# Low parts of six gate weights: from a VectorE subtraction to a ScalarE negative and an accumulating DMA

## The diff under test

ScalarE, behind each rounding of a gate weight, also writes the staged slice times -1 into the low part's place in fp32r, so that it holds minus the rounded part. GpSimd then issues a DMA that reads the slice again from memory and adds it there. The six VectorE subtractions go. GpSimd issues the first two of these DMAs ahead of its first step, the others in steps 2, 3, 5 and 6, behind `low_A`. The first gate tile waits for the six DMAs; ScalarE's first copy of x_conv waits for ScalarE's own second negative instead of VectorE's second subtraction.

```diff
@@ gpsimd
+        def weights_low(n):
+            src, _place, _h, lo = WTS[n]
+            pool.wait_ge(wn, n - NM + 1)
+            pool.dma_start(lo, src.bitcast(F32R), accum_op=ALU.add).then_inc(wd, 16)
+
         def body(b):
             gates, nxt = b > 0, b + 1 < B
             for n in range(STEPS):
                 p = n // 2
                 low_A(b, n)
+                if first(b) and n - 1 in GATE_AT:
+                    weights_low(GATE_AT[n - 1])
                 if n in (7, 11):
                     split_c(b, n // 11)
...
         def late():
+            for n in FIRST_GATE:
+                weights_low(n)
             for b in range(B):
                 body(b)
@@ scalar
         def weights_high(n):
-            _s, place, hi, _l = WTS[n]
+            _s, place, hi, lo = WTS[n]
             act.wait_ge(wl[n], 16)
             nc.scalar.copy(hi, place).then_inc(wh, 1)
+            if n >= NM:
+                nc.scalar.activation(lo, place, ACT.Copy, scale=-1.0).then_inc(wn, 1)
...
             if first(b):
-                act.wait_ge(wo, NM + DC)
+                act.wait_ge(wn, DC)
@@ vector
-                for n in first_gate_weights:
-                    weights_low(n)
                 nodes_late(last_sums)
...
-                if first(b) and n in GATE_AT:
-                    weights_low(GATE_AT[n])
@@ tensor
             if first(g_b) and g_k == 0:
-                pe.wait_ge(wo, NW)
+                pe.wait_ge(wd, 16 * (NW - NM))
```

More of the change, by code:

```diff
@@ L553, in _ @@
             def _(v):
-                (nodes_early, square_s, operands, low_msg, mask, weights_low, first_gate_weights,
-                 nodes_late) = nodes_vector(v)
+                (nodes_early, square_s, operands, low_msg, mask, nodes_late) = nodes_vector(v)
                 links = [0]
@@ L1091, in nodes_stage @@
     wo = m.sem("n_weights_lo")
+    wn = m.sem("n_gate_weights_minus_hi")
+    wd = m.sem("n_gate_weights_lo_by_dma")
     bs = m.sem("n_biases_summed")
@@ L1600, in late @@
             norm(B - 1, NT - 1)
-        return early, square_s, operands, low_msg, mask, weights_low, FIRST_GATE, late
+        return early, square_s, operands, low_msg, mask, late
     def tensor(pe):
```

## The computation

```python
h = relu(bn(conv1(xc)));  x_conv = relu(bn(conv2(h)) + xc).T        # conv2 has 17 taps
A = exp(-dist(s)) * mask;  x_nmp = A @ relu(x @ w_msg.T + b_msg)
gi = concat([x_conv, x_nmp]) @ w_ih.T + b_ih                        # w_ih: 768 x 512
gh = x @ w_hh.T + b_hh                                              # w_hh: 768 x 256
r, z = sigmoid(gi_r + gh_r), sigmoid(gi_z + gh_z)
n = tanh(gi_n + r * gh_n)
x = layernorm(x + (1 - z) * n + z * x)
```

## Baseline

| | before |
|---|---|
| time, median of 3 runs | 385.21 us (385.01 to 385.99) |
| the profiled execution | 388.71 us, span of its slowest core 386.9 us |
| TensorE busy | 352.3 us (91%) |
| VectorE busy | 300.9 us (78%) |
| ScalarE busy | 146.2 us (38%) |
| GpSimd busy | 88.5 us (23%) |
| chain that ended last | PE 53%, DVE 26%, issue 9%, ACT 4%, DMA 4% |
| the six subtractions (VectorE, L1447) | about 0.95 us each, starting from 198.1 to 215.9 us |
| GpSimd's low parts of A (L1280), 32 | 1391 ns mean |

### Its profile

How to read it: one execution, slowest core, us unless ns; L and a number is a source line. 1 busy time by engine, 2 the same in 40 slices (tenths; PEclk the granted TensorE clock), 3 DMA queues, 4 the chain that set the end, 5 groups by cost and what they waited for, 6 DMA issues and landing times.

```text
span 386.9 us, 4519 instructions; the slowest of 8 cores (379.2 to 386.9 us)
## 1 busy us (share of the span) xinstructions
PE 352.3 (91%) x1565; PEld 269.9 (70%) x1565; DVE 300.9 (78%) x504; ACT 146.2 (38%) x245; POOL 88.5 (23%) x92
## 2 busy tenths in 40 slices
PE   2989966988999999979999799999999989999992
PEld 0455765866888888648876477688787767778882
DVE  1428658898987788899989977788787787786885
ACT  1367835263337133420356614314423423422211
POOL 0122000000113002100135735111313443530242
PEclk9999957787888888878889999999999999999997
DMA  7999940000088605504445411201312221010110
GB/s 202 262 322 288 296 179 2 0 0 2 27 117 145 119 1 81 81 2 115 183 132 193 135 60 42 80 16 41 109 43 81 83 81 55 16 41 27 42 42 27
DMA packets 23247, 36.49 MB, mean 94 GB/s; under 512 B 2328, under 2 KB 15064, under 8 KB 23224
## 3 DMA queue, kind: packets, MB, share of 16 engines
q1 hardware_dynamic: 19224, 30.88, 25.7%
q0 software_dynamic: 3712, 5.24, 8.5%
q10 hardware_dynamic: 288, 0.08, 0.1%
HBM read 26.76 MB, written 4.19 MB: 80 GB/s over the span
## 4 chain that ended last, share of the span: by engine, by line
PE 53%; DVE 26%; issue 9%; ACT 4%; DMA 4%; SPq 2%; POOL 1%; POOLq 0%; DVEq 0%; ACTq 0%
PE f_pY L83 35%; PE f_pT L83 6%; DVE Dlo L633 4%; DMA w<-in_l_w 4%; PE f_pH L83 3%; PE f_pY L939 2%; ACT E L1348 2%; PE f_pH L1643 2%; DVE res L1533 2%; DVE outt L1548 2%; DVE E L1492 1%; DVE rz L1506 1%; PE f_pY L948 1%; DVE y L734 1%; PE f_pT L1622 1%
## 5 line engine op out<-in xcount | busy, mean ns | idle before, releaser
L83 PE MATMUL f_pY<-Dhi,whi 128*128 128x512 f32 x140 | 62.9, 449 | 7.1 <-DVE Dlo L633 3.7
L83 PE MATMUL f_pY<-Dlo,whi 128*128 128x512 f32 x140 | 61.9, 442 | 0.0
L83 PE MATMUL f_pY<-Dhi,wlo 128*128 128x512 f32 x140 | 61.8, 442 | 0.0
L1280 POOL TENSOR_TENSOR Alo<-E,Ahi 128x512 fp32r<-128x512 f32 x32 | 44.4, 1391 | 56.3 <-ACT Ahi L1359 56.3
L1492 DVE TENSOR_TENSOR E<-E,adj 128x512 f32<-128x512 f32 x32 | 29.7, 932 | 20.2 <-ACT E L1348 20.1
L83 PEld LDWEIGHTS f_pY<-Dhi,whi 128*128 128x128 f32 x140 | 31.5, 225 | 15.5 <-issue 5.4
L467 ACT CAST Dhi<-Dt 128x1036 fp32r<-128x1036 f32 x18 | 18.3, 1057 | 49.0 <-DVE Dt L690 21.2
L83 PEld LDWEIGHTS f_pY<-Dlo,whi 128*128 128x128 f32 x140 | 31.6, 226 | 6.2
L83 PEld LDWEIGHTS f_pY<-Dhi,wlo 128*128 128x128 f32 x140 | 31.3, 224 | 6.6
L1383 ACT ACTIVATE th<-rz 128x512 f32<-128x512 f32 x16 | 10.1, 634 | 57.6 <-DVE rz L1506 57.6
L83 PE MATMUL f_pY<-Ahi,msgh 128*128 128x512 f32 x64 | 26.3, 411 | 0.5 <-POOL Alo L1280 0.5
(11 more groups left out here) (236 smaller groups left out, 833.1 us busy)
## 6 DMA issues: line engine op xcount, KB each, us to landing
adj<-in_adjT SPq DMA_DIRECT2D x32, 256.0 KB, 2.7
w<-in_l_w SPq DMA_DIRECT2D x10, 512.0 KB, 11.6
even<-in_conv_w SPq DMA_DIRECT2D x2, 1152.0 KB, 19.2
x<-in_x SPq DMA_DIRECT2D x4, 512.0 KB, 17.4
odd<-in_conv_w SPq DMA_DIRECT2D x2, 1024.0 KB, 19.6
y<-xlo POOLq DMA_DIRECT2D x4, 512.0 KB, 6.6
n_x<-x_scratch SPq DMA_DIRECT2D x16, 128.0 KB, 2.3
out<-outt SPq DMA_DIRECT2D x16, 128.0 KB, 1.9
```

Of the source, the lines that this page charges most:

```text
L83: last = nc.tensor.matmul(out, a, b, start=start and k == 0, stop=stop and k == len(steps) - 1)
L1280: nc.gpsimd.tensor_tensor(Alo[:, a], E[:, n % 4], Ahi[:, a].bitcast(F32), ALU.subtract).then_inc(alo_r, 1)
```

## Forecast, written ahead of the run

TensorE was taken to bound what follows the first gate tile; late gathers and the last DMA's landing end that tile at 226.7 instead of 224.8 us, about +2.1 us in all, giving 387.3 us, range 385.0 to 389.7.

## On the chip

Run time went up by 2.8%.

| | before | after |
|---|---|---|
| time, median | 385.01 us | 396.49 us (393.13 to 397.24, 5 runs) |
| ratio after / before | | 1.028 (95% interval 1.0243 to 1.0317) |
| the profiled execution | 388.71 us | 396.49 us |
| TensorE busy | 352.3 us | 357.2 us |
| VectorE / ScalarE / GpSimd busy | 300.9 / 146.2 / 88.5 us | 296.8 / 150.0 / 91.7 us |

The change costs about 10.8 us by the ratio (11.5 us between the two medians).

What follows compares the result with a forecast made beforehand.

Steps and rivals of the forecast that it cites:

- The gathers start 2.9 us late: First batch: two DMA issues ahead of GpSimd's first Alo make it ready at 202.6 us, so TensorE's gathers start 2.9 us late.
- From the first gather to the end of the first gate tile: First batch on TensorE: gathers from 202.6 us, gate tile from about 222.5, ending at 226.7 instead of 224.8 us.
- strongest way to the other side: Last DMA lands by 219.5 us, higher TensorE clock catches up late gathers: about 384.0 us; faster by over 0.3% given 0.10.
- What follows is bound by TensorE and shifts whole: Everything behind the first gate tile shifts with it: about +2.1 us, with a little for slower adjacency loads.
- The last DMA would hold the first gate tile: The first gate tile, started at 216.9 us before, waits for all six DMAs; the last lands at 222.5.
- ScalarE's added work in steps 1, 2, 4 and 5: ScalarE gets 1.65 us instead of 0.83 in these steps, placing its last negative at about 216.8 us.
- At most about 3.6 us can be won: Between 186 and 226 us, TensorE's waits for mlo (1.9 us), ylo (1.2) and Alo (0.5) bound the gain.

## Looking back

### Why the prediction was wrong

**Main cause.** The change made the kernel 10.8 us slower (1.028 times) mostly because GpSimd issues two DMAs, the second behind ScalarE's second negative, before it makes the first low part of A that TensorE needs. TensorE stands still for 2.55 us ahead of its first gather on all eight cores. Its clock goes from 2.4 to 1.2 GHz there and stays down for about 34 us on four cores, and for 14 to 20 us from a later halt on the other four. It comes back 4 to 6 us into the first gate tile. With these two issues moved behind the first two low parts, and nothing else changed, the kernel took 388.8 us instead of 396.5. The kernel before, with nothing but a late first low part (a halt of 3.3 us), took 397.1 us instead of 385.4; there two cores kept their clock through the same halt and took 7.5 us less than the others from the distance matmul ahead of the halt to the end of the first gather behind the first gate tile.

**"The gathers start 2.9 us late": right, and a little long.** The halt was 2.55 us on all eight cores; on the slowest the first gather came 3.0 us behind the distance matmul ahead of it, against 0.4 us before.

**From the first gather to the end of the first gate tile: the step that failed.** The prediction let this work run at the pace of before: 202.6 to 226.7 us, which is 24.1 us. So it priced the halt by its length alone and put at nothing what the clock does behind it. It measured 35.1 us on the slowest core (197.2 to 232.3): matmuls of 128x512 started 0.43 us apart instead of 0.23. Counted from the distance matmul ahead of the halt to the end of the first gather behind the gate tile, this core took 12.1 us more than before: 2.55 of halt, and 9.5 of slower matmuls. With the halt filled by 11 matmuls that nobody reads, the same stretch took 33.1 us instead of 39.7, and the whole kernel 391.0 us instead of 396.5. So some 6.7 of the 12.1 us are gone when the clock is held up; the other 5.4 are halts and the last DMA. The prediction used the clock only as something that might help, in its strongest way to the other side; it went the other way.

The trace of before had a row that could have raised the question, on a core that the prediction did not read. Core 1 before, busy time of PE, PEld, DVE, ACT, POOL, then PE's granted clock:

```profile
214.00:218.00 4.00, 2.08 (x9) 1.39 (x9) 3.96 (x5) 0.62 (x1) 4.00 (x3) 1.00 0.33 98
218.00:222.00 4.00, 4.00 (x12) 2.67 (x10) 1.55 (x2) 0.63 (x1) 0.31 (x1) 0.58 0.23 66
```

Just behind halts of 1.2 and 1.9 us, in which TensorE waited for low parts of the gates' inputs (ylo, mlo), its clock was at 0.50 for some 3 us; cores 2 and 7 did the same. The 7 and 8 tenths on the page of before, which is of core 5, are something else: cores 2 to 5 were at 0.81 for long stretches with TensorE busy, up to 205 us.

**"What follows is bound by TensorE and shifts whole": right.** Behind the stretch just counted core 6 took 160.6 us before and 160.9 after.

**The last DMA would hold the first gate tile: the mechanism was right, but it hardly showed in the change.** It was estimated to land 4.8 us after its issue ended; the four DMAs of this kind (those of w_ih) took 5.1 to 8.5 us from the issue's start to landing. With the first two issues moved, TensorE waited 0.3 to 2.9 us for the last one, which took 7.08 us on the slowest core. In the change as made, TensorE was so slow by then that this wait was 0.3 us or nothing. With the halt filled, the first gate tile started 24.2 us behind the first gather on core 6, against 19.9 in the prediction: counted from the first gather, the last issue ended 2.5 us later than it had it, and the landing took 6.5 us from there instead of 4.8.

**ScalarE's added work in steps 1, 2, 4 and 5: partly right.** It matters only through GpSimd, which waits for each negative in program order. With the first issues moved, a low part that could have been made at 206.8 was ready at 210.8 (the issue ahead of it began at 208.6, after the negative), which is a halt of 2.3 us. The prediction had no such later halts. Without any DMA, in a kernel whose low parts are then wrong, the same negatives cost nothing that shows.

**"At most about 3.6 us can be won": not reached.** Without the DMAs, the kernel was 1.8 us faster than before (ratio 0.9953). The wait of 1.9 us for mlo (the low part of a gate input that VectorE makes) stayed on all cores although the subtractions were gone: on its core 5 VectorE had a mask of 2.5 us and a sum of gate biases of 1.8 us ahead of mlo.

**The sum from the runs:** 383.7 us with the subtractions off VectorE and no DMA; 388.8 with the DMAs, issued behind the low parts (landing, and low parts held up by issues); 396.5 with the first two ahead (halt and clock). The forecast of 387.3 us is near the middle figure, a kernel in which TensorE mostly keeps its clock and waits for the last DMA. For the change itself it would have been 3.7 us short even with the halt filled (391.0).

### What to carry to other kernels

Before an instruction is put into the program of a lightly loaded engine, look at which output of that engine is next on TensorE's path, and put the new one behind it; a light load says nothing about order. Price a halt of TensorE of 2 to 3 us by its length and, as a case of its own, by the stretch behind it at half clock, up to the next dense run of matmuls. On four of the eight cores here that was about 34 us. If such a halt can't be avoided, matmuls that nobody reads are a cheap test of what the clock costs: here 11 of them gave back about 5 us.

### What the runs showed of the hardware

**The lower clock can last although TensorE is never idle.** In the changed kernel, core 6 was at 0.50 from 197.2 to 230.2 us with TensorE busy in every stretch. Its work there was six matmuls of 128x512 and one of 16 rows per step. It came back 4.4 us into the first gate tile, which is an unbroken run of 128-row matmuls (225.80 to 230.23). The Trainium skill, page "TensorE: Matmul & The Clock Gate", Part 1, describes the way back up as a matter of sustained busyness; the trace differs between cores: here 28 us of this mix did not bring it back on core 6, while cores 0 and 1, with the same mix behind the same halt, were back after some 3 us (core 0: matmuls of 0.63 us from 198.8 to 200.5, of 0.40 us from 201.9). All eight cores of the changed kernel were back at 1.00 within 4 to 6 us of the start of the first gate tile. But with the first two issues moved, two cores came back within the steps, after some 10 and 14 us. What decides it was not tried.

**The same halt does not bring down every core.** A halt of 2.55 us (the changed kernel) did it at once on six cores of eight, for about 34 us on four and some 3 us on two; one of 3.3 us (the kernel before with a late first low part) did it on six of eight, for about 34 us on all six. What decides it on a given core is open.

**VectorE was slow beside GpSimd.** A mask of 128x512 with both inputs in SBUF took 0.68 us in one place and 4.87 us beside three of GpSimd's low parts in a row; kernel after, core 6, VectorE's timeline:

```profile
195.27 4.87 DVE L1503 TENSOR_TENSOR E<-E,adj 128x512 f32<-128x512 f32 x1 [2.82 <-ACT E L1359]
...
227.08 0.68 DVE L1503 TENSOR_TENSOR E<-E,adj 128x512 f32<-128x512 f32 x1
```

The Trainium skill, page "GPSIMD Engine Reference", section "Key points", says that GpSimd shares its SBUF interfaces with VectorE and contends with its instructions that have two SBUF inputs. The rows agree: the long mask ends at 200.14, 0.55 us behind GpSimd's run (195.53 to 199.59). No run took the two apart, and the DMA share was high in that stretch too (1.01).

**An accumulating DMA of 384 KB from memory** took 0.87 us to issue on GpSimd, whose next low part began 0.6 us after the issue did, and 5.1 to 8.5 us from issue to landing (the four of w_ih in the kernel after, core 6).
